# One program for attention, routing and experts: batches routed and scattered inside the self attention's loop, the shared expert behind it

## The chip, the cores and the metric
The kernel runs on one core of a Trainium2 chip. Its time is the device time in microseconds of one execution. TensorE (PE) does matmuls and loads their weights, VectorE (DVE), ScalarE (ACT) and GpSimd (POOL) work elementwise, SyncE (SP) mostly issues DMAs; GpSimd issues those DMAs whose rows go to computed places (scatters).

## The reference
x is 8 batches of 512 tokens, 256 wide, in float32. A gated cross attention (16 heads, over ctx) gives x1; then a gated block works on layernorm(x1):
```
x  = x + tanh(g_xattn) * cross_attention(layernorm(x), ctx)
x  = x + tanh(g_ffn) * ffn(layernorm(x))
ffn(X):
  nx = rmsnorm(X, g1);  X = X + attention(nx Wq, nx Wkc, nx Wvc) Wo      # 4 heads, one shared compressed K and V
  nx = rmsnorm(X, g2);  logits = nx Wr + expert_bias                     # 8 experts
  topw, topi = top_k(softmax(logits), 2);  topw = softmax(topw)
  out = X + swiglu(nx, shared) + sum over the 2 of topw * swiglu(nx, expert)
```
swiglu is silu(x w1) * (x w3) times w2, all 256 wide.

## The kernel before
Two programs run one after the other. The first holds the cross attention (`cross_stage`) and the self attention (`self_stage`, calls from `self_attention`); the second is `experts`.

`self_stage` is a loop over batches, software-pipelined by hand. A body b has 8 units (2 pairs of heads x 4 tiles of tokens, `UNITS`); in each, TensorE turns and weighs the probabilities of batch b and scores those of the next, and at places A, B and C of a unit it takes a task from the table `TASKS`: X turns the normalised x of the next batch, K and Q project it, V turns values, W (two halves) multiplies the attention's result of batch b-1 by Wo, Y turns its normalised result for the experts, L makes its 32 columns of logits. Tasks share one PSUM bank, so a task waits until the one before it is freed (`freed`). VectorE in each unit takes maxima, copies a transposed block (L1091), divides (L1061, L1064); at fixed units it takes the statistics of the x of batch b+2 (L1029), adds the residual behind W0 and W1 (`add_res`, L1073), normalises for the experts (`normalize_moe`, L1048) and makes `base` (L1080), the part of the output without experts. GpSimd makes layernorm factors and rms factors (L935). ScalarE does exponentials and copies, and stores x_moe (the transposed rows for the shared expert) and the logits. SP's queue has, per body, load x (L836), load the residual's two parts (L860, L862), store x_norm (L855), store x_tok (the rows for the experts, L870) and base (L866), in this order with waits between. A token's place is tile t, partition p with token = 128 t + p ("(t p)"), so each transfer moves 1 KB pieces.

The second program loads logits, constants and x, routes all 32 tiles of 128 tokens at once on VectorE (L1762 to L1810: top two of 8, softmax, ranks by a matmul with a triangular matrix L1895, running counts by a scan, places), and makes two tables of the expert and rows of each tile (L1724 to L1742). Batch by batch it runs the shared expert: the weights and x are each split into a high and a low part (L1642, L1647 on ScalarE, L1707, L1711 on VectorE) and multiplied in three products: 48 matmuls up (L1908), silu (L1662), product (L1816), split (L1665, L1818), 48 down (L1919), sum (L1825). Each batch also splits one expert's weights. Beside it GpSimd scatters each token's row twice, to its places in `rows_x` (64 scatters of 128 rows, L1604, 8 per batch). Once all rows and 8 blocks of blanks are stored, 72 tiles of 128 rows run through their expert (turn L1938, up L1969, turn L1946, down L1956), each scattered to `rows_y`; at the end the two results of each token are loaded, added to the sum (L1885, L1887) and stored. What waits for what is written by hand with semaphores; the order on each engine is that of the code.

Of the kernel before, what the change touches and what calls it, by code (L numbers as in the profile page):

```python
# [4 lines left out]

# [676 lines left out]
def self_stage(nc, ctx, banks, cross, side, x1, g_ffn, g1, wqT, wkvT, woT, g2, wrT, identity, key_rows, x_norm, base,  # L682
               x_moe, x_tok, logits):
# [7 lines left out]
    def sb(name, shape, dt=F32):  # L691
        return ctx.enter_context(nc.sbuf_tensor("sa_" + name, shape, dt))
# [1380 lines left out]
```

## Time and profile before
| | us |
|---|---|
| median of 3 runs | 1345.15 (1344.27 to 1347.77) |
| profiled execution | 1346.9, its span 1345.1 |
| TensorE busy in the span | 1150.8 (86%) |
| VectorE, ScalarE, GpSimd busy | 905.0, 670.2, 310.8 |
| span from cross attention's start to its end | about 0 to 623 |
| self attention | about 624 to 968 |
| second program up to the first tile's matmul | 969 to 1110.6 |
| tiles; end | 1110.6 to 1304; 1304 to 1345 |

A row of the trace names start and duration, engine, line and operation, what is written and read, and in brackets the engine's idle time ahead of it with what ended it. A clock of 1.00 is TensorE's higher level (2.4 GHz), 0.50 its lower (1.2 GHz).

### The profile page before, as it was taken

How to read it: one execution, taken by the hardware profiler on the slowest of the kernel's cores; microseconds unless marked ns; L12 is line 12 of the kernel's file. 1: busy time of each engine (PE TensorE's matmuls, PEld its weight loads, DVE VectorE, ACT ScalarE, POOL GpSimd, SP SyncE). 2: the span in 40 equal slices, each digit the busy share in tenths (PEclk: the TensorE clock that was granted, in tenths of full speed). 3: DMA queues.
4: the chain of work that ended last, by engine and by line, in shares of the span. 5: the costliest groups of instructions: out<-in, count | busy, mean ns of one | idle time of the engine just before them, and what ended most of it. 6: DMA issues, size and time to landing. Idle time of an engine off the chain costs nothing. (4 is left out here: it accounts for less than half of the span.)

```text
span 1345.1 us, 23742 instructions
## 1 busy us (share of the span) xinstructions
PE 1150.8 (86%) x6564; PEld 725.4 (54%) x6565; DVE 905.0 (67%) x1999; ACT 670.2 (50%) x1465; POOL 310.8 (23%) x563
## 2 busy tenths in 40 slices
PE   4899999999999999898899999999447839999970
PEld 2344545454454545444556666566336628888860
DVE  3777777777777786744677776767277636666655
ACT  2166666665656565656455565556124414444430
POOL 1000001010101010043233212300027863444440
PEclk9599999999999999999999999999778969999995
DMA  4413233322323232321022333122499852333329
GB/s 102 88 26 72 64 88 63 80 63 61 75 62 86 63 87 63 76 88 33 25 87 96 100 104 104 38 77 67 140 301 298 291 164 76 99 98 95 101 90 355
DMA packets 111333, 139.32 MB, mean 104 GB/s; under 512 B 14512, under 2 KB 91952, under 8 KB 111280
## 3 DMA queue, kind: packets, MB, share of 16 engines
q1 hardware_dynamic: 102448, 116.43, 31.5%
q0 software_dynamic: 6528, 17.90, 3.5%
q10 hardware_dynamic: 2304, 4.33, 0.9%
q8 instruction: 27, 0.44, 0.1%
q14 instruction: 26, 0.21, 0.1%
HBM read 69.74 MB, written 45.30 MB: 86 GB/s over the span
## 5 line engine op out<-in xcount | busy, mean ns | idle before, releaser
L480 DVE TENSOR_REDUCE xa_row_max<-at_ps_s 128x1 f32<-128x512 f32 x512 | 329.3, 684 | 142.4 <-PE at_ps_s L596 141.3
L376 ACT ACTIVATE xa_probs<-at_ps_t 128x512 f32<-128x512 f32 x512 | 285.1, 596 | 184.5 <-PE at_ps_t L607 183.4
L596 PE MATMUL at_ps_s<-xa_k_slab,xa_q_slab 96*128 96x512 f32 x512 | 248.2, 491 | 17.5 <-DVE xa_row_max L480 7.7
L607 PE MATMUL at_ps_t<-xa_q_slab,xa_k_slab 100*128 100x512 f32 x512 | 210.7, 416 | 0.4 <-ACT xa_probs L376 0.4
L596 PEld LDWEIGHTS at_ps_s<-xa_k_slab,xa_q_slab 96*128 96x128 f32 x512 | 100.0, 196 | 181.8 <-DVE xa_row_max L480 150.9
L619 PE MATMUL at_ps_o<-xa_probs,xa_v_aug 128*32 128x512 f32 x1024 | 137.2, 608 | 1.1 <-ACT xa_probs L376 0.9
L297 POOL TENSOR_TENSOR xa_tick<-xa_tick 128x1 f32<-128x1 f32 x40 | 7.7, 193 | 453.1 <-PE at_ps_o L619 371.9
L607 PEld LDWEIGHTS at_ps_t<-xa_q_slab,xa_k_slab 100*128 100x128 f32 x512 | 97.4, 191 | 24.6 <-ACT xa_probs L376 11.8
L1691 ACT ACTIVATE mo_s_act<-mo_ps_h 128x256 f32<-128x256 f32 x72 | 27.7, 384 | 107.1 <-PE mo_ps_h L1969 107.1
L903 POOL TENSOR_TENSOR sa_tick<-sa_tick 128x1 f32<-128x1 f32 x80 | 15.7, 201 | 280.8 <-DVE sa_mv L1034 160.4
L1604 POOL DMA_INDIRECT rows_x_scratch<-mo_x_rows,mo_slots x64 | 73.6, 1150 | 18.4 <-issue 17.5
L1091 DVE COPY xa_v_aug<-at_ps_t 128x512 f32<-128x512 f32 x64 | 44.0, 688 | 48.3 <-PE at_ps_t L1171 48.2
L1604 POOL DMA_INDIRECT rows_y_scratch<-mo_stage,mo_dest_u x72 | 71.0, 986 | 16.7 <-POOL mo_tick L1601 9.8
L1171 PEld LDWEIGHTS at_ps_t<-xa_ident,sa_probs 128*128 128x128 f32 x512 | 58.7, 143 | 29.6 <-issue 25.8
L1865 DVE TENSOR_TENSOR mo_h_full<-mo_s_act,mo_ps_h 128x256 f32<-128x256 f32 x72 | 30.3, 421 | 60.4 <-ACT mo_s_act L1691 60.4
L1185 PE MATMUL at_ps_o<-xa_v_aug,sa_values 128*64 128x128 f32 x1024 | 70.0, 279 | 0.0
L1171 PE MATMUL at_ps_t<-xa_ident,sa_probs 128*128 128x128 f32 x512 | 68.7, 278 | 1.0 <-DVE sa_probs L1064 0.9
L1004 ACT COPY xa_v_aug<-at_ps_t 128x512 f32<-128x512 f32 x64 | 37.2, 582 | 62.5 <-PE at_ps_t L1171 62.2
L1054 DVE TENSOR_REDUCE sa_neg_max<-at_ps_m 128x1 f32<-128x512 f32 x64 | 41.2, 685 | 35.9 <-PE at_ps_m L1202 35.9
L1969 PE MATMUL mo_ps_h<-mo_w_hi,mo_x_hi 128*128 x144 | 58.7, 408 | 6.3 <-DVE mo_x_lo L1843 4.5
L1185 PEld LDWEIGHTS at_ps_o<-xa_v_aug,sa_values 128*64 128x64 f32 x1024 | 54.6, 136 | 10.5 <-issue 8.7
L1064 DVE TENSOR_SCALAR sa_probs<-sa_probs,sa_r_inv 128x512 f32<-128x512 f32 x128 | 58.6, 500 | 2.3
(211 smaller groups left out, 2361.8 us busy)
## 6 DMA issues: line engine op xcount, KB each, us to landing
mo_x_rows<-rows_x_scratch SPq DMA_DIRECT2D x72, 129.0 KB, 2.1
xa_k_slab<-xa_k_hi SPq DMA_DIRECT2D x128, 64.0 KB, 2.4
xa_q_slab<-xa_q_hi SPq DMA_DIRECT2D x64, 128.0 KB, 2.4
mo_x_rows<-x_tok_scratch SPq DMA_DIRECT2D x16, 512.0 KB, 5.9
mo_stage<-in_w13T SPq DMA_DIRECT2D x9, 512.0 KB, 6.7
xa_xt<-in_x SPq DMA_DIRECT2D x8, 512.0 KB, 3.6
xa_k_slab<-xa_k_lo SPq DMA_DIRECT2D x64, 64.0 KB, 2.3
xa_q_slab<-xa_q_lo SPq DMA_DIRECT2D x32, 128.0 KB, 2.4
```

Of the source, the lines that this page charges most:

```text
L376: act.activation(probs[:, i % 8, :], ps_t[:, i % T_BANKS, :], ACT.Exp, scale=DK ** -0.5).then_inc(exp_done, 1)
L480: dve.tensor_reduce(row_max[:, par, t, c:c + 1], ps_s[:, i % S_BANKS, :], AX.X, ALU.max).then_inc(max_done, 1)
L596: pe.matmul(ps_s[:, i % S_BANKS, :], q_slab[0:96, 2 * p + c // 2, t * P:(t + 1) * P], k_slab[0:96, HP * p + c, :], start=True, stop=True). ...
L607: pe.matmul(ps_t[:, i % T_BANKS, :], k_slab[0:100, HP * p + h, c * P:(c + 1) * P], q_slab[0:100, 2 * p + h // 2, :], start=True, stop=True ...
L619: mm = pe.matmul(ps_o[32 * j:32 * j + 32, :], v_aug[:, c, HP * p + j, :], probs[:, (HP * k + j) % 8, :], start=(c == 0), stop=(c == QT - 1 ...
L1054: dve.tensor_reduce(neg_max[:, v % 4, a:a + 1], score_bank(v, a), AX.X, ALU.max, negate=True)\
L1064: dve.tensor_scalar(probs[:, v % 4, a, :], probs[:, v % 4, a, :], r_inv[:, a:a + 1], None, ALU.mult)\
L1091: dve.tensor_copy(pT[:, u % 2, 1, :, :].rearrange("p c q -> p (c q)"), ps_p[:, 1, :]).then_inc(p_copied[1], 1)
L1171: mm = pe.transpose(ps_p[:, a, c * P:(c + 1) * P], probs[:, u % 4, a, c * P:(c + 1) * P], ident[:, :])
L1185: mm = pe.matmul(ps_o[KC * a:KC * a + KC, t * P:(t + 1) * P], values[:, c, :], pT[:, v % 2, a, c, :], start=(c == 0), stop=(c == QT - 1), ...
L1604: pool.indirect_dma_start(dst, bass.IndirectOffsetOnAxis(ap=index, axis=0), src, None).then_inc(signal, 16)
L1969: mm = pe.matmul(ps_h[:, 0, u % 2, :], x[:, u % 2, h * P:(h + 1) * P], w[:, bass.ds(values[u + 2] + h * 2 * F, 2 * F)], start=(n == 0), st ...
```

## The change
- There is one program. `placer` gives each tile of SBUF a fixed address, so that experts' weights can be filled while the attention runs. The logits' and x_tok's way through DRAM, the second load of constants, and self attention's last half body (`body(B)`) are gone.
- Tokens lie "(p t)": token = 4 p + t within a batch, so each partition moves 4 KB in one piece.
- Routing (`route_stage`) is done per batch: body b routes batch b-2 in 16 steps placed by `ROUTE_AT`; TensorE's new task N (`ranks`, 5 small matmuls) stands at unit 1, place A; ScalarE's `exponentials` at units 0 and 2. SP copies the normalised rows within SBUF into `x_rows` (`copy_rows`, 2 DMAs of 512 KB), having waited until the scatters of the batch before have landed. GpSimd scatters batch b-2 behind its rms of b-1.
- Each body splits the weights of one expert, in 4 pieces at units 3 to 6 (`load_w`, `w_high`, `w_low`).
- Behind the loop `experts` writes out a drain for each engine: the self attention's last tasks for batch 7, the routing of batches 6 and 7, and the shared expert of all batches, two `up` halves and a `down` each; tables in batch 4. Then tiles and end as before.

```diff
@@ self_stage
-    TASKS = {(0, "B"): ["V"], (0, "C"): ["X0"], (1, "B"): ["X1"], (1, "C"): ["W0"], (2, "B"): ["W1"],
+    TASKS = {(0, "B"): ["V"], (0, "C"): ["X0"], (1, "A"): ["N"], (1, "B"): ["X1"], (1, "C"): ["W0"], (2, "B"): ["W1"],
+    ROUTE_AT = {(0, "turned"): [0, 1], (0, "divided"): [2, 3, 4], (1, "turned"): [5, 6], (1, "divided"): [7, 8],
+                (2, "max"): [9, 10], (2, "turned"): [11, 12], (3, "max"): [13, 14], (3, "turned"): [15]}
...
         def body(b, lo, hi, prev):
             if hi >= 2:
                 load_x(sp, b + 2)
             if lo < 0:
+                experts["w_free"](sp, b - 1, 0)
                 load_res(b - 1)
+                experts["load_w"](sp, b - 1, 0)
             if hi >= 2:
                 store_xf(b + 2)
...
             if lo < 0:
-                store_tok(b - 1)
+                route["copy_rows"](sp, b - 1, xn2, (xn2_ready, b))
                 store_base(b - 1)
...
             if lo < 0:
                 rms(b - 1)
+            if lo < -1:
+                route["scatter"](pool, b - 2)
@@ route_stage
+    def copy_rows(sp, b, xn2, made):
+        past(sp, scattered, BATCH_ROWS * b)
+        sp.wait_ge(*made)
+        for j in range(TOP):
+            sp.dma_start(x_rows[:, j, :, 0:D], xn2[:, :, :]).then_inc(rows_copied, 16)
...
+    def scatter(pool, b):
+        past(pool, borne, b)
+        past(pool, scattered, BATCH_ROWS * b)
+        pool.wait_ge(rows_copied, 32 * b + 32)
+        pool.wait_ge(step, STEPS_OF * b + STEPS_OF)
+        pool.tensor_tensor(tick[:, 1:2], tick[:, 0:1], tick[:, 0:1], ALU.add).then_inc(borne, 1)
+        for t in range(QT):
+            for j in range(TOP):
+                pool.indirect_dma_start(rows_x, bass.IndirectOffsetOnAxis(ap=slots[:, j, t:t + 1], axis=0),
+                                        x_rows[:, j, t, :], None).then_inc(scattered, 16)
@@ experts, SP behind the loop
+        load_res(B - 1)
+        sp.wait_ge(late["pv_done"], UNITS * B)
+        load_base(0, 2)
+        load_x(sp, 2)
...
+        sp.wait_ge(late["xn2_ready"], B)
+        load_base(2, 5)
+        route["copy_rows"](sp, B - 1, late["xn2"], (late["xn2_ready"], B))
+        load_x(sp, 4)
+        load_x(sp, 5)
+        sp.wait_ge(*route["scattered"])
+        sp.wait_ge(late["base_stored"], 16 * B)
+        sp.wait_ge(late["moe_stored"], 16 * B)
+        load_base(5, B)
+        load_x(sp, 6)
+        load_x(sp, 7)
@@ experts, TensorE behind the loop
+        def tensor(pe, task, weigh_values, freed):
+            weigh_values(B, 0)
+            ex["up"](pe, 0, 0)
+            task("W", 0, B - 1, [freed("L", 0, B - 2)])
+            ex["up"](pe, 0, 1)
+            task("W", 1, B - 1, [freed("W", 0, B - 1)])
+            ex["up"](pe, 1, 0)
+            task("N", 0, B - 2, [freed("W", 1, B - 1)])
+            ex["down"](pe, 0)
+            task("Y", 0, B - 1, [freed("N", 0, B - 2)])
+            ex["up"](pe, 1, 1)
+            task("Y", 1, B - 1, [freed("Y", 0, B - 1)])
+            ex["up"](pe, 2, 0)
+            task("L", 0, B - 1, [freed("Y", 1, B - 1)])
+            ex["down"](pe, 1)
+            ex["up"](pe, 2, 1)
+            ex["up"](pe, 3, 0)
+            task("N", 0, B - 1, [freed("L", 0, B - 1)])
+            ex["down"](pe, 2)
+            ex["up"](pe, 3, 1)
+            for b in range(4, B):
+                ex["up"](pe, b, 0)
+                ex["down"](pe, b - 1)
+                ex["up"](pe, b, 1)
+            ex["down"](pe, B - 1)
```

Three places in the order of the instructions. The first is VectorE in body 6, from the division of unit 1 to the add behind W0 (in bodies 2 to 5 the statistics stand behind that division as well). Before:
```order
L1064 TENSOR_SCALAR sa_probs<-sa_probs,sa_r_inv 128x512 x2
L1054 TENSOR_REDUCE sa_neg_max<-at_ps_s 128x1 x2
L1091 COPY xa_v_aug<-at_ps_t 128x512
L1061 RECIPROCAL sa_r_inv<-sa_r_sum 128x2
L1064 TENSOR_SCALAR sa_probs<-sa_probs,sa_r_inv 128x512 x2
L1073 TENSOR_TENSOR xa_probs<-at_ps_m,xa_probs 128x512
```
After:
```order
L1105 TENSOR_SCALAR sa_probs<-sa_probs,sa_r_inv 128x512 x2
L1424 TENSOR_TENSOR mo_chosen<-mo_chosen,mo_at 128x32 x2
L1428 TENSOR_REDUCE mo_slot_f<-mo_chosen 128x8
L1095 TENSOR_REDUCE sa_neg_max<-at_ps_s 128x1 x2
L1433 CAST mo_slots<-mo_slot_f 128x8
L1436 TENSOR_REDUCE mo_total<-mo_weight 128x4
L1138 COPY sa_pT<-at_ps_t 128x512
L1439 RECIPROCAL mo_total<-mo_total 128x4
L1442 SCALAR_TENSOR_TENSOR mo_apart<-mo_weight,mo_total 128x4
L1102 RECIPROCAL sa_r_inv<-sa_r_sum 128x2
L1105 TENSOR_SCALAR sa_probs<-sa_probs,sa_r_inv 128x512 x2
L1114 TENSOR_TENSOR sa_x_146<-at_ps_m,sa_xf_res 128x512
```
Routing steps 7 to 12 (L1424 to L1442) now stand ahead of the add (L1073 before, L1114 now) that W1 waits for.

The second is TensorE in unit 0 and 1 of the same body. Before: scores, X0, turn, weigh, X1:
```order
L1202 MATMUL at_ps_m<-sa_kv,sa_q 128x512
L1202 MATMUL at_ps_m<-sa_k_up,sa_q 128x512
L1127 MATMUL at_ps_m<-xa_ident,sa_xn 128x128 x4
L1171 MATMUL at_ps_t<-xa_ident,sa_probs 128x128 x8
L1185 MATMUL at_ps_o<-xa_v_aug,sa_values 64x128 x8
L1127 MATMUL at_ps_m<-xa_ident,sa_xn 128x128 x4
```
After, from the turn on:
```order
L1230 MATMUL at_ps_t<-xa_ident,sa_probs 128x128 x8
L824 ISA
L1471 ISA
L1473 MATMUL at_ps_m<-mo_both,mo_before 128x40
L1475 MATMUL at_ps_m<-mo_both,mo_before 128x32
L1475 MATMUL at_ps_m<-mo_both,mo_before 128x24
L1475 MATMUL at_ps_m<-mo_both,mo_before 128x16
L1475 MATMUL at_ps_m<-mo_both,mo_before 128x8
L824 REGISTER_ALU
L1244 MATMUL at_ps_o<-sa_pT,sa_values 64x128 x8
L824 REGISTER_ALU
L1184 MATMUL at_ps_m<-xa_ident,sa_xn 128x128 x4
```
The task N, five matmuls of 40 to 8 columns, stands between the turn (L1230) and the weighing (L1244), ahead of X1 (L1184).

The third is SP's queue from the end of the self attention. Before: the last bodies' stores, the end of the program, and the first loads of the second:
```order
L870 DMA x_tok_scratch<-xa_probs 128x4x256
L866 DMA base_scratch<-xa_xn 128x4x256
L1266 UNCONDITIONAL_BRANCH
L1500 UNCONDITIONAL_BRANCH
L1516 DMA mo_acc<-logits_scratch 128x256
L1518 DMA mo_bias<-in_expert_bias 128x8
L1518 DMA mo_gate<-in_g_ffn 128x1
L1518 DMA mo_iota<-in_iota 128x8
L1518 DMA mo_place_base<-in_place 128x8
L1519 DMA mo_before<-in_before 128x256
L1520 DMA mo_extras<-in_dest 128x128
L1503 DMA mo_xT<-x_moe_scratch 128x1024
```
After:
```order
L894 DMA sa_xf_res<-x_norm_scratch 128x1024
L896 DMA sa_x_res<-x_scratch 128x1024
L1641 DMA mo_acc<-base_scratch 128x2x1024
L1621 DMA mo_xT<-x_moe_scratch 128x1024
L1630 DMA mo_stage<-in_w13T 128x2x512
L1630 DMA mo_stage<-in_w2T 128x2x256
L900 DMA base_scratch<-sa_base_sb 128x1024
L1621 DMA mo_xT<-x_moe_scratch 128x1024
L1641 DMA mo_acc<-base_scratch 128x3x1024
L1483 DMA ro_x_rows<-sa_xn_148 128x4x256 x2
L1621 DMA mo_xT<-x_moe_scratch 128x1024 x2
L1641 DMA mo_acc<-base_scratch 128x3x1024
```
The loads of constants and logits are gone; x of batches 2 to 5, the weights of the shared expert's pass and base follow the last residual directly, and the copies of rows (L1483) stand among them. The last base load (L1641) and x of batches 6 and 7 follow only after the wait for all scatters.

## Rows read from the trace of the kernel before
**Rows 1.** Windows of the span: us, busy us (x instructions) per engine, TensorE clock, DMA share, GB/s.

```profile
705.00:745.00 40.00, 37.77 (x284) 24.70 (x284) 28.99 (x66) 22.80 (x59) 11.27 (x23) 1.00 0.28 94
...
948.00:969.00 21.00, 10.03 (x46) 7.87 (x42) 3.72 (x7) 4.18 (x12) 1.40 (x3) 0.72 0.43 141
...
969.00:1110.00 141.00, 81.03 (x392) 65.51 (x392) 83.21 (x230) 42.65 (x56) 83.74 (x106) 0.80 0.81 255
...
1304.00:1345.00 41.00, 0.04 (x1) 0.00 (x0) 20.14 (x18) 0.00 (x0) 2.17 (x3) 0.52 0.90 317
```

**Rows 2.** TensorE around the program boundary: start us, us, line, operation [idle before <-released by].

```profile
947.22 1.09 PE L1185 MATMUL at_ps_o<-xa_v_aug,sa_values 128*64 128x128 f32 x16
...
963.54 3.55 PE L1161 MATMUL at_ps_m<-sa_wr,xa_key_init 128*128 128x8 f32 x16 [0.87 <-ACT xa_key_init L967]
...
987.51 2.04 PE L1895 MATMUL mo_ps_y<-mo_acc,mo_before 128*128 128x256 f32 x4 [20.42 <-DVE mo_acc L1781]
```

**Rows 3.** The scatters' line in 969 to 1110: durations in ns, and transfer landing.

```profile
L1604 POOL DMA_INDIRECT rows_x_scratch<-mo_x_rows,mo_slots x64: 956/964/2541, 998.9 to 1101.3; - x64
...
DMA to landing us min/median/max: 2.4/5.6/7.9
```

**Rows 4.** The chain that ended last, about the first tile; GpSimd's undisturbed scatter.

```profile
1104.66 2.16 DMA mo_x_rows<-rows_x_scratch
...
1110.59 2.92 PE mo_ps_h L1969 x6
...
1094.97 0.96 POOL L1604 DMA_INDIRECT rows_x_scratch<-mo_x_rows,mo_slots  x1 [0.30 <-issue]
```

**Rows 5.** Groups of VectorE instructions in 969 to 1110.

```profile
L1707 DVE TENSOR_TENSOR mo_w_lo<-mo_stage,mo_w_hi 128x1536 fp32r<-128x1536 f32 (+1 forms) x9 | 15.7, 1747 | 0.0
...
L1775 DVE FIND_INDEX8 mo_acc<-mo_acc 128x8 uint32<-128x8 f32 x32 | 4.4, 160 | 0.0
```

**Rows 6.** TensorE's waits for VectorE in a self attention body.

```profile
765.83 2.00 PE L1149 MATMUL at_ps_m<-sa_wo,sa_oT 128*128 128x256 f32 x8 [1.34 <-DVE xa_probs L1073]
...
772.82 1.98 PE L1137 MATMUL at_ps_m<-sa_xnT,sa_wq 128*128 128x512 f32 x4 [0.82 <-DVE xa_probs L1073]
```

**Rows 7.** The sync queue's x loads of two successive bodies.

```profile
752.36 0.40 SPq L836 DMA_DIRECT2D sa_xt<-x_scratch  x1
...
793.39 0.39 SPq L836 DMA_DIRECT2D sa_xt<-x_scratch  x1
```

**Rows 8.** VectorE's statistics and GpSimd's rms in one body.

```profile
759.63 1.40 DVE L1029 BATCH_NORM_STATS2 sa_stats<-sa_xt 128x6 f32<-128x256 f32 x4
...
777.13 1.15 POOL L935 TENSOR_TENSOR sa_rms<-sa_rms,sa_neg_half 128x4 f32<-128x4 f32 x1
```

**Rows 9.** DMA issues: KB each, median us from issue to landing.

```profile
sa_xt<-x_scratch SPq DMA_DIRECT2D x8, 512.0 KB, 4.8
...
x_tok_scratch<-xa_probs SPq DMA_DIRECT2D x8, 512.0 KB, 3.0
...
x_moe_scratch<-xa_key_init ACTq DMA_DIRECT2D x8, 512.0 KB, 2.8
...
mo_xT<-x_moe_scratch SPq DMA_DIRECT2D x8, 512.0 KB, 6.6
...
mo_acc<-base_scratch SPq DMA_DIRECT2D x1, 1536.0 KB, 10.9
```

**Rows 10.** TensorE in one batch of the shared expert.

```profile
1032.77 0.39 PE L1908 MATMUL mo_ps_h<-mo_x_hi,mo_w_hi 128*128 128x512 f32 x1
...
1035.51 0.39 PE L1908 MATMUL mo_ps_h<-mo_x_hi,mo_w_hi 128*128 128x512 f32 x1
...
1041.18 0.39 PE L1919 MATMUL mo_ps_y<-mo_w_hi,mo_h_hi 128*128 128x256 f32 x1 [0.94 <-DVE mo_h_lo L1818]
...
1042.59 0.28 PE L1919 MATMUL mo_ps_y<-mo_w_hi,mo_h_lo 128*128 128x256 f32 x1
```

**Rows 11.** TensorE behind the tables.

```profile
1027.84 0.58 PE L1919 MATMUL mo_ps_y<-mo_w_hi,mo_h_hi 128*128 128x256 f32 x1 [5.71 <-DVE mo_h_lo L1818]
```

More of the change, by code:

```diff
@@ L679, with self_stage @@
            (6, "A"): ("T", 1), (6, "B"): ("W", 0), (7, "B"): ("W", 1)}
[L682 to L692, printed above, removed]
+def self_stage(nc, ctx, banks, cross, side, place, late, x1, g_ffn, g1, wqT, wkvT, woT, g2, wrT, identity, key_rows,
+               x_norm, base, x_moe, x_tok, logits):
     def sem(name):
@@ L1260, in cross_attention, with experts @@
+ATTENTION = []
 def cross_attention(nc, *operands):
-    CROSS[:] = operands
+    ATTENTION[:] = [operands]
 def self_attention(nc, *operands):
+    ATTENTION.append(operands)
+def experts(nc, x_moe, x_tok, logits_in, base, g_ffn, g2, bias, w13T, w2T, iota, identity, before, steps, upto,
+            tile_ids, place0, dest0, blank, rows_x, rows_y, out):
+    w_bytes = 4 * N_W * W_ALL
+    beside_at = S1_AT + 2 * w_bytes - 2 * 4 * W_ALL
+    after_at = S1_AT + 2 * w_bytes + 2 * 4 * W_ALL
+    own_at = after_at + 6 * 4 * QT * D + 4 * TOP * QT * ROW
+    own_at += -own_at % 32
+    tile = 4 * QT * D
@@ L1268, in self_attention @@
                  (("ps_s", [P, S_BANKS, T]), ("ps_t", [P, T_BANKS, T]), ("ps_o", [P, T]), ("ps_m", [P, M_BANKS, T]))]
[L1269 to L1271 removed]
+        probs_at = own_at + 5 * tile
+        keys_at = probs_at + 4 * tile
+        limit = BASE + 212800
+        own, own_ends = placer(nc, "sa_", (own_at, limit))
+        place = {"own": own}
+        place["after"], after_ends = placer(nc, "sa_", (after_at, own_at))
@@ new lines, in experts @@
+        small_at = keys_at + 4 * (2 * T + QT * KC + D + 2 * DH * D + DH * 2 * KC + DH * E) + 32 * 32
+        place["small"], small_ends = placer(nc, "mo_", (small_at, limit))
+        place["x_rows"] = nc.alloc_sbuf_tensor_at("ro_x_rows", [P, TOP, QT, ROW], F32, offset=after_at + 6 * tile)
+        side, late = {}, {}
+        where = {"k_slab": beside_at, "s1_end": own_at, "key_init": probs_at}
+        cross = cross_stage(nc, ctx, banks, side, where, *ATTENTION[0])
+        route = route_stage(nc, ctx, place, bias, before, place0, dest0, iota, blank, rows_x)
@@ new lines, in experts, with gpsimd @@
+        late["route"] = route
+        late["experts"] = {}
+        self_ = self_stage(nc, ctx, banks, cross, side, place, late, *ATTENTION[1])
+        ex = expert_stage(nc, ctx, banks, late, cross["ident"], route, place, x_moe, base, w13T, w2T, steps, upto, tile_ids,
+                          blank, rows_x, rows_y, out)
+        late["experts"].update(ex)
+        gate, ps_m = late["gate"], late["ps_m"]
+        assert own_ends()[0] <= small_at, (own_ends(), small_at)
+        def gpsimd(pool, rms):
+            rms(B - 1)
+            route["scatter"](pool, B - 2)
+            route["scatter"](pool, B - 1)
+            ex["gpsimd"](pool)
```

1401 lines of the change are left out of this document (748 added, 653 removed).

## Prediction
> **What bounds the kernel now.** I read the stretches first, to see which engine fills each stage. Inside the self attention's loop TensorE is busy 37.77 of 40 us and VectorE only 28.99, so TensorE sets the pace and VectorE has 11.0 us to spare per body [rows 1]. In 948 to 969 TensorE works 10.03 of 21 us at a granted clock of 0.72; in 969 to 1110, which holds the start of the second program, the routing, the shared expert and the scatters, it works 81.03 of 141. The tiles follow up to 1304; the last 41 us are transfers (DMA share 0.90, TensorE busy 0.04 us). So there are two badly used stretches, 948 to 1110, and they are what this change rewrites.
>
> The boundary rows say why the first is idle [rows 2]: the last values of the loop are weighed from 947.22, the logits' 16 matmuls take 3.55 us from 963.54, at the lower clock (the stretch's mean of 0.72 holds both), and nothing runs on TensorE until 987.51, 20.42 us idle, while the second program reloads and VectorE routes all 4096 tokens. For the second I followed the chain of what ended last, and found GpSimd: 64 scatters, median 964 ns, the first at 998.9 and the last at 1101.3, 102 us; 64 x 0.964 are 62, the rest is issue (0.30 apart where nothing else stands between), longer ones and waits for rows [rows 3, 4]. Then the first tile is loaded (1104.66, 2.16 us) and the first tile matmul starts at 1110.59 [rows 4].
>
> **What the change adds to the loop.** Routing of a batch becomes some 29 VectorE instructions per body. Few are wide: FIND_INDEX8 takes 160 ns with a new one each 0.14 us [rows 5], and dependent ones of this size follow each other at about 0.2 us, so 4 MAX, 4 FIND and 21 others are 4 x 0.07 + 4 x 0.14 + 21 x 0.2 = 5.0 us. A quarter of an expert's weights, 384 of the 1536 columns that take 1747 ns [rows 5], is about 0.5 us with its fixed part; four are 2. Together 7 of VectorE's 11 idle us: as a sum it fits. But order matters, since TensorE waits for VectorE at two places in a body already: for add_res before W1 (1.34 us) and before Q0 (0.82) [rows 6]. Everything put ahead of these shows there at once:
> - ahead of W1 stand steps 0 to 12, 3.7 us, spread over three units in which VectorE still has idle time. Bound below 0, above 1.4 (steps 5 to 8 and 11, 12, which follow its last idle stretch there); I take 0.9.
> - ahead of Q0 stand steps 13 to 15, 5 instructions of 0.2: 1.0. The upper bound with a weight piece is 1.5.
> - task N is five small matmuls: 16 of the logits' take 3.55 [rows 2], 0.22 each at half speed, so 0.11 at full; 0.6 us.
> That is 2.5 per body, in bodies 2 to 6: 12.5. Body 7 has instead the weights and two splits of a batch's x (1024 columns, 1024/1536 of 1.75 = 1.2 each), with two weight loads; 4. Body 1 has only weights: 0.5. Sum 17.
>
> A second cost is a new wait on SP's queue. copy_rows waits until the scatters of the batch before have landed, and store_base and the next load_x are queued behind it. In the present loop load_x goes out at 752.36 and 793.39, one body being 41.03 us [rows 7], and the statistics that need it stand at 759.63, so at 800.7 in the next body [rows 7, 8]. GpSimd ends its rms at 777.13 + 1.15 = 778.3 [rows 8]; shifted by 2.5 that is 780.8. Eight scatters and a tick are 12 (8 x (0.96 + 0.30 of issue) is 10.1 [rows 4], and 1.9 for the tick, the start and a slower one), landing takes 2.4 to 7.9 [rows 3], I take 4.5, which gives 797.3. SP then issues two copies, a store and the load, 1.3: 798.6. The load lands in 4.8 us when alone [rows 9], up to 8 behind two copies: 803.4 to 806.6, against a slot at 800.7 + 2.5 = 803.2. So it misses by 0.2 to 3.4, I take 1.5, in four bodies: 6. The loop ends 23 later, at 970.2 instead of 947.2.
>
> **The drain.** Behind the loop TensorE's work is: 1.1 for the last weighing; 16 up halves of 12 matmuls, 2.74 each (1032.77 to 1035.51 [rows 10]), 43.8; 8 downs of 24, 2 x 1.41 (1041.18 to 1042.59 [rows 10]), 22.6; W 3.6, L 1.8, Y 1.2, N 1.2. Sum 75.3. On top of it come the waits. Through up(3,1) there are 39.3 us of matmuls and about 5 of waits (2 at Y0, whose rows take add_res, square sums, rms and normalize_moe; 3 where routing, exponentials and silu stand in one line on ScalarE and VectorE). Silu, product and two splits of batch 3, 2.6, and steps 13 to 15, 1.2, put the end of the last routing at +48. Only then can GpSimd scatter batch 7: 10 us, +58, landed 4.5 later, +63. SP waits for exactly this before it loads the last base (1.5 MB, 10.9 alone) and x of batch 6 (6.6 alone) [rows 9]. The x must land behind 1.5 MB, I put it at +72 (lower bound +69.5, the x alone; upper +80, one after the other), and its splits, 1.0 and 1.2, let up(6,0) start at +74.5. By then TensorE has done everything up to up(5,1), 55.9 us of work and 8 of waits, at +64, so it idles some 10 us. The tables, for which TensorE waits 5.71 us today [rows 11], are covered by this idle time; if the scatter's wait were gone they would show in full. The rest is 4 ups and 3 downs, 19.5, about 2 for the clock, which idle time of 10 us pulls down as it did in 948 to 969 (0.72 of 21 us is 6 us lost had TensorE been full; a shorter idle time and a third of it, an estimate), 3 for x of batch 7, whose load is issued last, and 2.6 for the last batch's chain. End at +101.6, so at 1071.8.
>
> First tile: its load landed at 1106.8 and its matmul began at 1110.59 [rows 4]; loads now wait ready, but add_shared, turn and two splits remain, 4: 1075.8, against 1110.6. **-34.8**.
>
> Tiles are the same instructions: 0. The end stage moves 12.6 MB in 1 KB pieces; the new layout has 4 KB per partition. The two forms stand side by side as stores of 512 KB: 2.8 us (4 KB per partition) against 3.0 [rows 9], 7%, and 7% of 35 us is 2.5; bounds 0 and 5. The cross attention's loads get the same layout and are hidden by its 559 us of TensorE: 0.
>
> Sum: the loop's 23 are in the 1075.8 already, so -34.8 and -2.5: **-37.3**. The profiled span 1345.1 belongs to a run of 1346.9, 1.8 over the median 1345.15; the difference applied to the median gives **1307.9**.
>
> **A rule against it.** The longest scatter took 2.541 us where the median is 0.964 [rows 3], with VectorE at work for 83.21 of the 141 us around them [rows 1]. The Trainium skill (SBUF — State Buffer, "Who interferes with whom") says that VectorE and GpSimd share a port pair as an exclusive lock: VectorE instructions in two-port modes, or with two inputs from SBUF, shut GpSimd out for their whole length. By it most scatters in the loop, where VectorE is busier than in the shared expert, would stretch. The trace has only few of them long, so the sum uses the median.
>
> **Rivals.**
> 1. The drain runs at TensorE's pace and the loop absorbs its additions. For: VectorE's 11 idle us. Against: SP's wait for the last scatter, which has no cover that I can find. 947.2 + 10 + 75.3 + 5 + 4 = 1041.5, -69.1, -2.5: **1273.6**. Chance 0.17.
> 2. The loop stalls more: the x load misses its slot by 6 instead of 1.5 (+18 over four bodies) and W1 by its upper bound (+5). For: landing up to 7.9 and queueing behind two copies. **1331**. Chance 0.15.
> 3. Slower: each scatter of the loop takes 2.54, because VectorE holds GpSimd off. Then eight are 8 x 2.84 = 22.7 instead of 10, and each of four statistics comes 12.7 later, the drain's as well: 5 x 12.7 = 63, **1371**. From 37.3 / 5 = 7.5 us per group of eight upwards (1.9 per scatter) the gain is gone. For: the longest row. Against: the median beside the same VectorE work. Chance 0.04.
> 4. The change doesn't do what it says, since the shared expert may still wait for the routing; then the gap moves and stays. That needs the loop's costs and a drain of 125: -12 or so and smaller; within the range's upper end, and no change at all with 0.02.
>
> **How the numbers follow.** The likeliest case has 0.62, its own range is 1288 to 1325 (landing of x at +69.5 or +80, end stage 0 or 5, loop 8 less or more). The range 1272 to 1336 leaves out half of rival 1, a third of rival 2 and rivals 3 and 4's tails, under 2 in 10. A measurement of this kernel can tell about 0.3%, 4 us: faster 0.94, same 0.02, slower 0.04.
>
> **What would show it.** Right: a loop period near 45 us, with TensorE's waits before W1 and Q0 at 2.2 and 1.8; no idle time over 3 us between the loop and up(6,0); there one of 10 or more, ended by VectorE's split of x behind a load behind GpSimd's last scatter; first tile matmul near 1076; tiles as before, 194 from first matmul to end; end stage about 38. Wrong: a period over 48 or scatters with a median over 1.3 us in the loop; last scatter landed before TensorE has reached up(5,1); an end stage unchanged at 41.

## The result and the profile after

The changed kernel takes 1336.69 us (median of 7 executions, 1334.01 to 1340.22), the kernel before 1349.14 beside it (7, 1344.27 to 1351.58); the ratio is 0.9918, with a 95% interval of 0.9896 to 0.994. The interval leaves out 1, so the kernel is faster, but by less than 1%: some 11 us by the ratio, where 37 were forecast. The profiled span is 1336.3 against 1345.1.

Four stretches of the changed kernel, in the columns of rows 1:

```profile
705.00:745.00 40.00, 36.00 (x258) 25.05 (x257) 30.77 (x93) 23.27 (x60) 6.58 (x20) 0.91 0.33 113
...
948.00:969.00 21.00, 19.43 (x160) 13.27 (x158) 19.41 (x58) 12.88 (x32) 4.98 (x6) 1.00 0.66 236
...
969.00:1110.00 141.00, 115.83 (x684) 95.14 (x681) 85.85 (x214) 61.25 (x118) 30.48 (x33) 0.89 0.44 145
...
1304.00:1336.00 32.00, 0.00 (x0) 0.00 (x0) 19.60 (x16) 0.00 (x0) 0.00 (x0) 0.50 0.96 379
```

These are the same times, not the same work: 948 to 969 now lies inside the loop, and 969 to 1110 holds the loop's end and the first tiles. The end stage moves 379 GB/s instead of 317. The first row has lost: 36.00 busy us of 40 instead of 37.77, and the clock is at 0.91. The stretch that the change rewrites compares from the last weighing of the loop to the first matmul of the first tile, in the kernel before and in this one:

```profile
947.22:1110.59 163.37, 91.84 (x450) 74.17 (x449) 87.04 (x238) 47.46 (x70) 85.13 (x109) 0.79 0.76 240
```

```profile
994.30:1104.69 110.39, 91.62 (x529) 77.94 (x529) 66.16 (x163) 46.57 (x77) 21.52 (x24) 0.90 0.50 164
```

TensorE is busy as long as before, 91.6 us, but idle 18.8 instead of 71.5. So the gap is mostly filled, and it must be the loop that has become longer. Four points of TensorE's order, once before and once after, give the ledger of the 8.8 us:

| | before | after | by then | forecast |
|---|---|---|---|---|
| last weighing of the loop begins | 947.22 | 994.30 | +47.1 | +23 |
| first matmul of the first tile | 1110.59 | 1104.69 | -5.9 | -34.8 |
| last tile's matmuls done | 1304.0 | 1297.4 | -6.6 | -34.8 |
| end of the span | 1345.1 | 1336.3 | -8.8 | -37.3 |

So the stretch from the loop's end to the first tile shrank from 163.4 to 110.4 us, forecast 105.6. It is the loop that missed, by 24 us. Its 47.1 are 2.9 ahead of its start, 7.4 more for one wait at its start, 37.1 in bodies 1 to 6 taken from W1 to W1 (8.7, 4.8, 6.3, 6.2, 6.5 and 4.6), and -0.3 from the last W1 on.

One body of it, from W1 to W1 (836.95 to 884.15), takes 47.2 us instead of 41.0 [rows 7]. As stretches, first the body of the kernel before from load x to load x, then this one:

```profile
752.36:793.39 41.03, 38.45 (x290) 25.21 (x290) 29.62 (x69) 23.45 (x60) 11.27 (x23) 1.00 0.27 90
```

```profile
836.95:884.15 47.20, 41.57 (x298) 27.41 (x298) 35.27 (x105) 25.54 (x66) 19.73 (x33) 0.96 0.36 128
```

Of the 6.2 us TensorE is busy 3.1 (41.57 less 38.45) and idle 3.1 (5.63 less 2.58). Its rows in and ahead of the body say with what:

```profile
814.35 1.09 PE L1230 MATMUL at_ps_t<-xa_ident,sa_probs 128*128 128x128 f32 x8 [1.04 <-DVE sa_probs L1105]
...
818.86 1.92 PE L1218 MATMUL at_ps_m<-sa_wr,sa_moeT 128*128 128x8 f32 x16 [0.90 <-ACT sa_moeT L1006]
...
820.64 1.77 PE L1230 MATMUL at_ps_t<-xa_ident,sa_probs 128*128 128x128 f32 x8
...
822.34 1.98 PE L1244 MATMUL at_ps_o<-sa_pT,sa_values 128*64 128x128 f32 x16
...
827.54 0.41 PE L1473 MATMUL at_ps_m<-mo_both,mo_before 128*128 128x40 f32 x2
...
827.78 1.04 PE L1475 MATMUL at_ps_m<-mo_both,mo_before 128*128 128x32 f32 x8
...
836.95 1.99 PE L1206 MATMUL at_ps_m<-sa_wo,sa_oT 128*128 128x256 f32 x8 [1.64 <-DVE sa_x L1114]
...
844.33 1.98 PE L1194 MATMUL at_ps_m<-sa_xnT,sa_wq 128*128 128x512 f32 x4 [1.23 <-DVE sa_x L1114]
```

The last two are the waits of [rows 6], 1.34 and 0.82 before, now 1.64 and 1.23: the routing ahead of the adds. The first two are new: TensorE waits for VectorE's division (L1105), and for ScalarE's turned rows ahead of the logits (L1218). The third and fourth are not waits: 8 turns in 1.77 and 16 weighings in 1.98 us, where 1.04 and 1.09 are usual in the same body. This is the lower clock, for some 4 us behind the logits. It stands in four of the five bodies up to 931.28; one, from 743.74 to 789.61, escaped it (clock 1.00) and took 45.87 us:

```profile
743.74:789.61 45.87, 40.19 (x299) 26.21 (x299) 34.87 (x105) 25.65 (x66) 19.93 (x33) 1.00 0.37 132
```

The fifth and sixth are task N, 10 entries: behind a turn that began at 826.51 the weighing begins at 828.75, 2.24 later, and 0.97 is what lies between them elsewhere, so N costs 1.27. (The code issues five matmuls for N and eight for the logits; the trace shows each as two entries. Where the expectations speak of 16 logits matmuls, they count entries.)

Why does VectorE divide late? Its own rows at that place, and behind them ScalarE's:

```profile
848.45 0.56 DVE L1767 TENSOR_TENSOR mo_w_lo<-mo_stage,mo_w_hi 128x384 f32 x1 [4.17 <-ACT mo_w_hi L1715]
...
853.34 0.56 DVE L1767 TENSOR_TENSOR mo_w_lo<-mo_stage,mo_w_hi 128x384 f32 x1 [1.37 <-ACT mo_w_hi L1715]
```

```profile
846.35 0.60 ACT L999 ACTIVATE sa_q<-at_ps_m 128x512 f32<-128x512 f32 x1 [3.79 <-PE at_ps_m L1194]
...
847.79 0.49 ACT L1715 CAST mo_w_hi<-mo_stage 128x384 f32 x1
...
852.67 0.51 ACT L1715 CAST mo_w_hi<-mo_stage 128x384 f32 x1
```

VectorE stood still 4.17 us for w_high (L1715, on ScalarE), since its w_low came next in its order, while the maxima for the next scores, ready on PSUM, were queued behind. ScalarE was not slow; it had w_high last in its unit, behind the copy of q (L999), for which it waited 3.79 us for TensorE, and behind the squares.

### The profile page after: what moved, and what is told of

Read it like the earlier page. It is cut to its first block, busy times and chain, and to the rows that moved or that the text cites. A ratio compares the mean times of both kernels' runs of the same rounds, so it can differ in the third digit from the quotient of the medians.

```text
span 1336.3 us, 23977 instructions
## 1 busy us (share of the span) xinstructions
PE 1164.9 (87%) x6640; PEld 738.3 (55%) x6641; DVE 916.6 (69%) x2143; ACT 682.3 (51%) x1503; POOL 297.0 (22%) x530
## 4 chain that ended last, share of the span: by engine, by line
PE 61%; DVE 17%; issue 6%; DMA 6%; ACT 4%; SPq 3%; POOL 1%; DVEq 1%; ACTq 0%; POOLq 0%
PE at_ps_s L632 10%; PE at_ps_o L655 8%; PE at_ps_s L1944 8%; PE at_ps_t L643 6%; DVE xa_row_max L516 6%; PE at_ps_m L1931 2%; DVE sa_neg_max L1095 2%; PE at_ps_t L1230 2%; PE at_ps_m L612 2%; PE at_ps_m L1194 2%; PE at_ps_m L1206 2%; PE at_ps_m L579 2%; PE at_ps_o L1244 2%; DMA mo_xT<-x_moe_scratch 2%; DMA mo_y_in<-rows_y_scratch 2%
## 5 line engine op out<-in xcount | busy, mean ns | idle before, releaser
L632 PE MATMUL at_ps_s<-xa_k_slab,xa_q_slab 96*128 96x512 f32 x512 | 249.1, 493 | 19.7 <-DMA xa_q_slab<-xa_q_lo 8.8
L1230 PEld LDWEIGHTS at_ps_t<-xa_ident,sa_probs 128*128 128x128 f32 x512 | 61.3, 149 | 48.0 <-DVE sa_probs L1105 32.7
L1230 PE MATMUL at_ps_t<-xa_ident,sa_probs 128*128 128x128 f32 x512 | 72.9, 289 | 16.0 <-DVE sa_probs L1105 16.0
L1752 ACT ACTIVATE mo_s_act<-at_ps_s 128x256 f32<-128x256 f32 x72 | 27.7, 385 | 106.5 <-PE at_ps_s L1944 106.5
L1037 ACT COPY sa_pT<-at_ps_t 128x512 f32<-128x512 f32 x64 | 37.4, 584 | 76.7 <-PE at_ps_t L1230 76.5
L1244 PE MATMUL at_ps_o<-sa_pT,sa_values 128*64 128x128 f32 x1024 | 75.1, 292 | 0.0
L1497 POOL DMA_INDIRECT rows_x_scratch<-ro_x_rows,mo_slots x64 | 67.5, 1054 | 19.1 <-issue 19.1
L1852 DVE TENSOR_TENSOR mo_h_full<-mo_s_act,at_ps_s 128x256 f32<-128x256 f32 x72 | 30.3, 421 | 59.8 <-ACT mo_s_act L1752 59.8
L1244 PEld LDWEIGHTS at_ps_o<-sa_pT,sa_values 128*64 128x64 f32 x1024 | 58.7, 144 | 10.5 <-issue 7.2
L1944 PE MATMUL at_ps_s<-mo_w_hi,mo_x_hi 128*128 x144 | 58.3, 405 | 6.5 <-DVE mo_x_lo L1830 4.5
L1105 DVE TENSOR_SCALAR sa_probs<-sa_probs,sa_r_inv 128x512 f32<-128x512 f32 x128 | 59.1, 503 | 2.3
L1944 PE MATMUL at_ps_s<-mo_w_lo,mo_x_hi 128*128 x144 | 57.5, 399 | 0.0
```

Of the source, the lines that this page charges most:

```text
L632: pe.matmul(ps_s[:, i % S_BANKS, :], q_slab[0:96, 2 * p + c // 2, t * P:(t + 1) * P], k_slab[0:96, HP * p + c, :], start=True, stop=True). ...
L1105: dve.tensor_scalar(probs[:, v % 4, a, :], probs[:, v % 4, a, :], r_inv[:, a:a + 1], None, ALU.mult)\
L1230: mm = pe.transpose(ps_p[:, a, c * P:(c + 1) * P], probs[:, u % 4, a, c * P:(c + 1) * P], ident[:, :])
L1244: mm = pe.matmul(ps_o[KC * a:KC * a + KC, t * P:(t + 1) * P], values[:, c, :], pT[:, v % 2, a, c, :], start=(c == 0), stop=(c == QT - 1), ...
L1497: pool.indirect_dma_start(rows_x, bass.IndirectOffsetOnAxis(ap=slots[:, j, t:t + 1], axis=0), x_rows[:, j, t, :], None).then_inc(scattered ...
L1944: mm = pe.matmul(ps_h[0][:, u % 2, :], x[:, 0, u % 2, h * P:(h + 1) * P], w[:, bass.ds(values[u + 2] + h * 2 * F, 2 * F)], start=(n == 0), ...
```

## The experiments

Ten kernels were run. The first four ask which of three suspected stalls cost what. Against the changed kernel only e2, e4 and what builds on e4 differ clearly in time; the intervals of e1 and e3 overlap its own, as e5's does e4's and e7's does e5's, so for these steps it is the rows that decide. The first suspect is the loop's start. There the residual's loads and x are issued behind a load of 1 MB of blanks (SP's rows), VectorE waits for x, and TensorE for VectorE:

```profile
677.64 0.73 SPq L1637 DMA_DIRECT2D rows_x_scratch<-in_blank  x1
...
678.47 0.60 SPq L869 DMA_DIRECT2D sa_xt<-x_scratch  x1
...
679.11 0.44 SPq L894 DMA_DIRECT2D sa_xf_res<-x_norm_scratch  x1
```

```profile
689.05 1.41 DVE L1069 BATCH_NORM_STATS2 sa_stats<-sa_xt 128x6 f32<-128x256 f32 x4 [8.23 <-DMA sa_xt<-x_scratch]
```

```profile
694.35 3.76 PE L1206 MATMUL at_ps_m<-sa_wo,sa_oT 128*128 128x256 f32 x8 [8.76 <-DVE sa_x L1114]
```

The waiting matmul is W1, which follows W0 in the order and waits for the add behind it; the expectations of e1 and e7 call it W0. Before the change it waited 1.35 at this place.

**e1: constants and blanks later.**

```diff
         def join():
             cross["all_stored"](sp)
-            experts["const_loads"](sp)
...
                 store_base(b - 1)
+            if hi == 1:
+                experts["const_loads"](sp)
```

> The changed kernel, with the four loads of constants and blanks (1 MB of them blanks) moved on SP's queue from ahead of the self attention's first loads to the end of body 6. Theory (the loop's first stall is a queueing stall: the residual's load lands 12.3 us after its issue, behind 1 MB of blanks, and W0 waits 8.8 us): the 8.8 us wait falls to about 1.3, the clock stays up, and the whole is 8 to 11 us shorter than the changed kernel, a span of 1325 to 1328. Rival (the residual is late because the two new weight loads and the 4 KB layout share the queues): wait stays above 5 us and the span above 1332.

Measured: 1333.33 us (1330.55 to 1335.05), ratio 0.989 (0.9846 to 0.9935), span 1332.2. W1's wait fell to 1.35, as the theory says, and the next body to 44.95 us from 49.39. Yet only 3 to 4 of the 8 to 11 us came out:

```profile
689.43 1.99 PE L1207 MATMUL at_ps_m<-sa_wo,sa_oT 128*128 128x256 f32 x8 [1.35 <-DVE sa_x L1115]
...
967.00 3.67 PE L1207 MATMUL at_ps_m<-sa_wo,sa_oT 128*128 128x256 f32 x8 [3.07 <-DVE sa_x L1115]
...
1067.57 0.80 PE L1885 MATMUL at_ps_s<-mo_x_hi,mo_w_hi 128*128 128x512 f32 x1 [9.07 <-DVE mo_x_lo L1773]
```

The blanks now stand ahead of body 7's loads, whose add waits 3.07 us for them, at the lower clock (3.67 us for W1's 8 entries, which take 1.99 in the first row). And the last row, the wait for x of batch 6, is 9.07 where it was 6.13. The stall was a queueing stall; moved to the end of another body it came back there, smaller. That body loads its own two sets of weights too; e7 tells the two apart.

**e2: w_low one unit later.**

```diff
-                if u in (3, 4, 5, 6) and lo < 0:
-                    experts["w_low"](dve, b - 1, 0, u - 3)
+                if u in (4, 5, 6, 7) and lo < 0:
+                    experts["w_low"](dve, b - 1, 0, u - 4)
```

> The changed kernel, with VectorE's part of the weight split (w_low) one unit later in the body, units 4 to 7 instead of 3 to 6; ScalarE's part (w_high) stays. Theory (VectorE stands still up to 4.2 us for w_high, and TensorE then waits for the division, 0.8 to 1.0 three times, and for the transposed rows, 0.9, after which the clock is at half for about 4 us): these waits vanish, a body takes 42.5 to 44 us instead of 47.2, and the span is 20 to 28 shorter, 1308 to 1316. Rival A (VectorE's mere amount of work is the cause): a body loses less than 1 us, span above 1330. Rival B (waits vanish, but the half clock stays, since it comes with the transfers): a body near 44.5 to 45, span 1316 to 1322.

Measured: 1324.59 us (1324.16 to 1325.87), ratio 0.9832 (0.9789 to 0.9874), span 1323.0, the largest gain of a single edit. One body:

```profile
787.16:831.58 44.42, 41.28 (x298) 27.64 (x298) 35.41 (x105) 25.34 (x66) 19.65 (x33) 0.96 0.38 136
```

```profile
813.63 1.92 PE L1218 MATMUL at_ps_m<-sa_wr,sa_moeT 128*128 128x8 f32 x16 [0.28 <-ACT sa_moeT L1006]
...
831.58 1.99 PE L1206 MATMUL at_ps_m<-sa_wo,sa_oT 128*128 128x256 f32 x8 [1.64 <-DVE sa_x L1114]
```

44.42 us instead of 47.2: the waits for the division are gone, that ahead of the logits fell to 0.28, and W1's 1.64 stayed. But the clock is 0.96 as before. The body lies between the theory's 44 and rival B's 44.5, the span 1 us above B's range, so B is nearest; the theory was right in the waits for the division, and wrong in that the half clock would go with them. Since a wait of 0.28 ahead of the logits was left, this run does not show that waits play no part in it. Rival A is out: VectorE did not have too much to do.

**e3: x loads ahead of the waits for scatters.** In the drain of the changed kernel TensorE waits four times for over 1.5 us before the first tile:

```profile
1020.45 0.63 PE L1212 MATMUL at_ps_m<-xa_ident,sa_xn 128*128 128x128 f32 x4 [1.54 <-DVE sa_xn L1088]
...
1047.59 0.80 PE L1884 MATMUL at_ps_s<-mo_x_hi,mo_w_hi 128*128 128x512 f32 x1 [3.83 <-DVE mo_x_lo L1772]
...
1073.99 0.80 PE L1884 MATMUL at_ps_s<-mo_x_hi,mo_w_hi 128*128 128x512 f32 x1 [6.13 <-DVE mo_x_lo L1772]
...
1095.97 0.39 PE L1897 MATMUL at_ps_m<-mo_w_hi,mo_h_hi 128*128 128x256 f32 x1 [2.78 <-DVE mo_h_lo L1782]
...
1104.69 0.79 PE L1944 MATMUL at_ps_s<-mo_w_hi,mo_x_hi 128*128 x1 [1.05 <-issue]
```

```diff
+        load_x(sp, 4)
         route["copy_rows"](sp, B - 1, late["xn2"], (late["xn2_ready"], B))
-        load_x(sp, 4)
         load_x(sp, 5)
+        load_x(sp, 6)
         sp.wait_ge(*route["scattered"])
...
         load_base(5, B)
-        load_x(sp, 6)
         load_x(sp, 7)
```

> The changed kernel, with the loads of x for batch 4 ahead of the copy of rows, and of batch 6 ahead of the wait for all scatters on SP's queue. Theory (two idle stretches of TensorE in the drain, 3.8 and 6.1 us with half clock behind each, come from x loads queued behind waits for scatters): both go, and the span is 8 to 13 shorter, 1323 to 1328. Rival (the time is taken by the tables or the chain behind the scatter, which then show): less than 4 us.

Measured: 1332.46 us (1328.93 to 1336.5), ratio 0.9895 (0.9846 to 0.9945), span 1328.3. The spans differ by 8, the medians by 4; the interval does not tell 4 from 8. The two waits did not go, they became smaller (3.83 to 2.62, 6.13 to 3.56):

```profile
1042.68 0.80 PE L1884 MATMUL at_ps_s<-mo_x_hi,mo_w_hi 128*128 128x512 f32 x1 [2.62 <-DVE mo_x_lo L1772]
...
1065.37 0.51 PE L1884 MATMUL at_ps_s<-mo_x_hi,mo_w_hi 128*128 128x512 f32 x1 [3.56 <-DVE mo_x_lo L1772]
```

Behind each x load stands the next thing, as the rival says. Ahead of the second it is the tables on VectorE (1055.92 to 1061.73). Ahead of the first it is the last routing together with ScalarE, which loads a function table, takes the routing's exponentials and only then splits x:

```profile
1038.02 1.28 ACT L1468 ACT_TABLE_LOAD   x1
...
1040.34 1.03 ACT L1722 CAST mo_x_hi<-mo_xT 128x1024 fp32r<-128x1024 f32 x1
```

**e4: the three together.**

> The three edits before together. If the three stalls are independent the gains add: 36 to 52 us off 1336, a span of 1285 to 1300. If one hides another (the drain now bound by scatters that begin no earlier, since routing is tied to the loop): 1300 to 1310.

Measured: 1311.4 us (1309.59 to 1312.87), ratio 0.9731 (0.9688 to 0.9774), span 1309.6. Against the changed kernel the spans of the three fell by 4.1, 13.3 and 8.0, in sum 25.4, and this one by 26.7. By the medians it is 19.7 and 25.3. Either way none of the three hides another; that they add up exactly is more than these runs can tell. The range expected was too high, since the three parts came out smaller than expected.

**e5: the routing behind the adds**, on top of e4.

```diff
-    ROUTE_AT = {(0, "turned"): [0, 1], (0, "divided"): [2, 3, 4], (1, "turned"): [5, 6], (1, "divided"): [7, 8],
-                (2, "max"): [9, 10], (2, "turned"): [11, 12], (3, "max"): [13, 14], (3, "turned"): [15]}
+    ROUTE_AT = {(0, "turned"): [0, 1], (0, "divided"): [2, 3, 4], (1, "turned"): [5, 6],
+                (2, "end"): [7, 8, 9, 10, 11, 12], (3, "end"): [13, 14, 15]}
...
                     add_res(b - 1, u - 2)
+                routing(b, lo, u, "end")
```

> The kernel with the three edits, and the routing's steps 7 to 12 moved on VectorE behind add_res of unit 2, steps 13 to 15 behind add_res of unit 3. Theory (the waits before W1, 1.64 against 1.34 before the change, and before Q0, 1.24 against 0.82, are the routing's steps ahead of the adds; nothing else): both fall back to 1.34 and 0.82, a body takes 43.7 instead of 44.4, span 1305 to 1306. If the half clock behind the logits (1.9 us per body) comes from these waits it goes too: a body at 42.3, span 1296 to 1298. Rival: the scatters start later (their places and weights come later) and the copy of rows and the next x load with them: a body stays at 44.4 or grows.

Measured: 1306.53 us (1302.4 to 1307.84), ratio 0.9695 (0.9656 to 0.9734), span 1305.3. TensorE's two waits in a body:

```profile
774.95 1.99 PE L1208 MATMUL at_ps_m<-sa_wo,sa_oT 128*128 128x256 f32 x8 [1.35 <-DVE sa_x L1115]
...
781.79 1.98 PE L1196 MATMUL at_ps_m<-sa_xnT,sa_wq 128*128 128x512 f32 x4 [0.69 <-DVE sa_x L1115]
```

They are those of the kernel before, and a body takes 42.6 to 43.9 us. That is the first half of the theory. The half clock did not go with these two waits: four of the first five bodies have it.

**e6: the kernel before, new layout alone.** The edits are `"b (t p) d"` to `"b (p t) d"` in its five views, and the table of the tokens' places.

> The kernel before the change with the token layout alone changed, so that every load and store moves 4 KB per partition in one piece. Theory: the end stage is 2 to 3 us shorter and the rest is hidden, 1342 to 1343, a ratio of 0.998. Rival: loads at the program boundary and the x_tok loads for the scatters gain as well, 3 to 8 us more, 1335 to 1340.

Measured: 1345.22 us (1341.0 to 1348.9, 10 executions), ratio 0.998 (0.9961 to 1.0). So the layout alone is worth some 3 us, between nothing and 5 by the interval; the rival, 1340 and less, is 7 us or more under the kernel before beside it and outside the interval. The end stage, from the last tile's matmul to the end, takes 39.3 us in its profiled execution instead of 41.3.

**e7: more fixes**, on top of e5 without e1's place for the constants.

```diff
                 experts["load_w"](sp, b - 1, 0)
+            if (lo, hi) == (-1, 2):
+                experts["const_loads"](sp)
...
                 elif b == 4:
-                    ex["tables"](dve)
+                    ex["tables"](dve, 0)
...
+                elif b == 5:
+                    ex["tables"](dve, 1)
```

> As the kernel with the routing behind the adds, with the constants and blanks loaded behind the weights' load of body 1, where 20 us follow without a load, instead of at the end of body 6, and with the tables in two halves, behind batch 4 and behind batch 5. Theory: the 4.2 us wait of W0 in body 7 goes and the drain's 3.6 us wait behind the tables is halved; 5 to 9 us less than the kernel with the routing behind the adds. Rival: the wait of body 7 comes from its own two weight loads and stays: 0 to 2 us less.

Measured: 1302.36 us (1296.93 to 1304.19), ratio 0.9665 (0.9622 to 0.9708), span 1300.1; 4 to 5 us less than e5, at the lower edge of what was expected. W1's wait in body 7, 4.11 in e5, is 1.35 again, with the weight loads still in place: the blanks were the cause. The wait behind the tables went from 3.56 to 2.79, not to half. With e8, which does not differ from it, this is the fastest kernel of the study, 45 us under the kernel before by the ratio. Two of its bodies show what is left in the loop:

```profile
775.12:818.80 43.68, 41.24 (x299) 27.51 (x299) 35.97 (x107) 25.39 (x65) 19.81 (x33) 0.96 0.39 138
...
818.80:861.43 42.63, 39.74 (x299) 26.37 (x299) 35.65 (x107) 25.44 (x65) 19.52 (x33) 1.00 0.40 142
```

The first has the half clock behind the logits (0.96) and takes 43.68; the second has not (1.00) and takes 42.63. So the half clock costs 1.05 us a body here, 1.5 busy us less waits that it covers. And 42.63 is 41.03 with 1.3 more busy us, which is N, and 0.3 more of waits.

**e8: w_high one unit earlier**, on top of e7 (units 2 to 5 instead of 3 to 6).

> The kernel with more fixes, and ScalarE's weight pieces one unit earlier, units 2 to 5 instead of 3 to 6. Theory A (the half clock behind the logits follows from TensorE's 0.27 wait for ScalarE ahead of them, since w_high stands ahead of the copies of the transposed rows): the wait goes, the half clock too, a body takes 42.3 or less instead of 43 to 43.6, span 1292 to 1295. Theory B (the half clock comes from the small matmuls of task N and the logits): it stays, the span is within 2 us of 1300. Rival: w_high meets weights that have not landed yet and stalls ScalarE: the span grows.

Measured: 1301.15 us (1299.78 to 1305.16), ratio 0.9648 (0.9632 to 0.9665), span 1303.3. The 0.27 wait stayed, and so did the half clock in two bodies (one in e7). The edit did not remove the wait, so theory A was not tried by it, and B is not decided either.

**e9: task N twice**, on top of e7.

> The kernel with more fixes, and task N's five matmuls issued twice (the same result). If N costs what its rows say, a body in the loop grows by 1.2 to 1.3 us, 8 to 10 us over all. If it brings the half clock with it, by more than 2.5.

One execution: 1315.91 us, span 1314.0, 13.9 over e7. A body:

```profile
778.04:822.81 44.77, 42.46 (x309) 28.78 (x309) 35.86 (x107) 25.42 (x65) 19.67 (x33) 0.96 0.38 135
```

44.77 us at a clock of 0.96, against 43.68 of e7 at the same 0.96: 1.1 for a second N. Over all the growth is more than the 8 to 10 expected, for five of the six bodies from W1 to W1 are now at 0.96 or 0.93, and one at 1.00, where in e7 one was at 0.96 and five at 1.00. In the first and the last of them the lower clock stands directly behind the doubled N:

```profile
722.92 0.39 PE L1476 MATMUL at_ps_m<-mo_both,mo_before 128*128 128x40 f32 x2
...
724.11 1.97 PE L1246 MATMUL at_ps_o<-sa_pT,sa_values 128*64 128x128 f32 x16
```

A single N is never followed so in the loops of the other kernels.

**e10: the kernel before, logits twice.**

> The kernel before the change, with the 16 matmuls of the logits issued twice (the same result). If small matmuls by themselves bring the clock down, the matmuls behind the logits run at half speed here as they do after the change, and a body grows by 3.5 us or more; if not, by 1.8, and the clock stays at 1.00 in the loop.

One execution: 1374.74 us, span 1372.9. Two of its bodies, and the rows behind the logits:

```profile
731.16:775.04 43.88, 41.71 (x304) 28.14 (x305) 29.66 (x68) 23.59 (x61) 11.26 (x24) 0.96 0.26 85
...
818.98:861.79 42.81, 40.25 (x305) 27.02 (x305) 29.67 (x68) 23.48 (x61) 11.27 (x24) 1.00 0.27 86
```

```profile
756.88 3.74 PE L1162 MATMUL at_ps_m<-sa_wr,xa_key_init 128*128 128x8 f32 x32
...
760.48 1.15 PE L1172 MATMUL at_ps_t<-xa_ident,sa_probs 128*128 128x128 f32 x8
...
761.56 1.98 PE L1186 MATMUL at_ps_o<-xa_v_aug,sa_values 128*64 128x128 f32 x16
```

Here is neither routing nor weight loading, no new transfer and no new wait at all, and the same thing happens: 16 weighings in 1.98 us behind the logits' 32 entries (matmuls of 8 columns, called narrow here, as N's of 8 to 40), in most bodies; the second body shown escaped (1.00) and took 42.81, which is 41.03 and the 1.8 of the added matmuls. The first grew by 2.9, less than the 3.5 expected. So the lower clock came here behind a longer run of narrow matmuls, without any new wait and without the transfers that e2's rival B named.

Whether narrow matmuls are the whole cause in the changed kernel is a different question, and the kept traces speak against it. The kernel before and its copy with the new layout have the logits once and no wait ahead of them: 0 of 14 bodies show the lower clock there. The changed kernel and e1 to e5, e7 and e8 also have the logits once. Where TensorE waited 0.27 to 0.90 us ahead of them, 24 of 35 bodies show it; where it did not wait, 1 of 13. N is not next to them: it stands some 8 us behind the logits, and 35 us ahead of the next. So the wait ahead of the logits remains the likelier partner of the narrow matmuls, and a run without it, with everything else kept, was not made.

## Why the prediction was wrong

- **"The loop ends 23 later": the step that failed.** It is 47.1 in the profiled executions. Its four terms:
  - *2.5 per body for VectorE's additions and N.* Measured 6.2 in the body shown; bodies 2 to 6 took 28.4 more in place of 12.5. N was priced at 0.6 and is 1.27: the price per matmul was taken from the logits' 16 entries, which are 8 matmuls, so N's five had to be ten entries, 1.1. The waits before W1 and Q0 were forecast as +0.9 and +1.0 and are +0.3 and +0.4; e5 shows that they are the routing ahead of the adds. What the sum lacked is twofold. First, w_low's wait for w_high: the sum counted the 0.5 us that a piece takes and not for whom VectorE waits ahead of it; e2 took it away for 2.8 a body. Second, the half clock behind the logits, which had no term. Of the body's 3.1 more busy us 1.27 are N and some 1.4 the clock (the body at 1.00 has 40.19, this one 41.57); 0.4 are open. Of its 3.1 more idle us 0.7 are the waits before W1 and Q0 and 2.8 the new ones before divided rows and logits, less one of 0.4 that is gone.
  - *6 for an x load that misses its statistics.* Measured 0. Counted from W1 (836.95), the scatters had landed by 25.1 and not 31.5: 1.6 us behind the last one's end (860.4, copy at 862.00) instead of 4.5. The load then went out at 31.4 (868.36), near the 32.8 of the sum, because the store of base ahead of it waited 4.0 us for VectorE, which the sum did not have. It lands 4.9 later (median), at 36.3. The statistics stood at 40.9 (877.82) without a wait for it, and even the slot of the sum, 37.4, would have held. So the chain exists but did not bind; two of its terms were off in opposite directions, and that they nearly cancelled is luck.
  - *Nothing at the loop's start.* Measured 7.4 (8.76 less 1.35) and a lower clock behind it: the next body has 4.4 more than the same body in e1. The loads of constants had been listed among the things removed, and not as moved: they stand in `join` on SP's queue, ahead of four loads that are needed at once.
  - The stretch ahead of the loop's start was 2.9 longer; the same place varies by up to 6 us among the twelve kernels (662.99 to 668.88 for one and the same task), with the clock from 620 to 660 between 0.87 and 0.96. It was not followed. Body 1, priced at 0.5, took 8.7 more, 4.4 of them with the stall at its start; body 7's 4 did not show before the last weighing (-0.3).
- **The drain: right in its sum and its main stall, not in its times.** 105.6 forecast, 110.4 measured, with the main stall where it was said, ended by VectorE's split of x behind a load behind the last scatter: 6.13 us, forecast about 10. But the last scatter ended 68 behind the last weighing and not 58, and TensorE, whose clock was 0.94 and 0.91 in the two stretches up to there, had finished up(5,1) at 73.6 and not at 64. Both were late by 10, so the wait between them came out near the forecast; that is luck. A second stall of the same kind (3.83, x of batch 4 behind the copy of rows, which waits for the scatters of batch 6) was not foreseen. That the tables would show once this cover is gone, e3 confirms (3.56).
- **Tiles and end stage: right.** 0 and -2.5 forecast, -0.7 and -2.2 measured; e6, where the layout alone is new, has -2.0 in the end stage.
- **The rivals.** The second, a loop that stalls more, forecast 1331 with a chance of 0.15, and is nearest to the time; but neither of its two places was the one. The third, scatters held off by VectorE, did not happen: the 64 in the changed kernel, 48 of them begun by 997 and so nearly all inside the loop, have

```profile
L1497 POOL DMA_INDIRECT rows_x_scratch<-ro_x_rows,mo_slots x64: 956/961/2865, 757.0 to 1061.3; - x64
```

  a median of 961 ns; two are over 1.5 us, one of 1.94 and one of 2.87. The Trainium skill (SBUF — State Buffer, "Who interferes with whom") lets a VectorE instruction in a two-port mode that was issued first shut GpSimd out for its whole length. If that happened here, it was in few scatters; what held the two long ones was not followed. The first rival, a loop that absorbs its additions, did not happen either, nor did the fourth, a gap that only moves.
- **Chances.** "Faster" at 0.94 held, by the 0.3% that the prediction took as the least it could tell. The range, 1272 to 1336, ended 0.7 below the time. It had been built on the two unknown prices in the loop (the additions and the x load), and neither on VectorE's wait inside w_low nor on a queue behind a moved load.

## What to carry to other kernels

Where work is put into an engine's idle time, the price is not its duration but what it waits for: ask for each inserted instruction when its input is made on the other engine, and what is queued behind it; here one unit later was worth 12 us (1336.69 to 1324.59). A load that is moved to another place of a queue is an addition there, even if it is removed elsewhere, and its bytes count against the loads behind it. And an idle gap filled at the end can be paid back in a loop of eight turns: take the ledger at fixed points of the order (last of the loop, first of the next stage) before explaining anything.
